# Product-key layer: ScalarE makes two of four one-hot chunks, inner products run a chunk ahead, key picks move forward

## What was changed

ScalarE makes the one-hot of u for chunks 1 and 3 (`hot_part`: a Square of iota minus u for each of 16 columns, then one Relu of 1 minus that), VectorE keeps chunks 0 and 2. `inner` of the next quarter stands before `gather_out` of this one in TensorE's queue, the first quarter of a tile's own inner products in that tile's last chunk. Key scores, picks, turn and copies stand a quarter of a tile earlier. TensorE reads the tile's tokens straight from `xT`, without ScalarE's staged copy. Left out below: semaphore names and the staging tile.

```diff
         hit = part(45056, 1024).bitcast(F16).rearrange("p (x c v r) -> p x c v r", x=2, c=GC // 4, r=4)
+        spare = splits[:].rearrange("p w s n -> p (w s n)")
+        hot = (part(22528, 2048).bitcast(F16).rearrange("p (c u) -> p c u", c=GC),
+               spare[:, 1024:3072].bitcast(F16).rearrange("p (c u) -> p c u", c=GC))
+        gap = (part(46080, 2048).bitcast(F16).rearrange("p (c u) -> p c u", c=GC),
+               spare[:, 3072:5120].bitcast(F16).rearrange("p (c u) -> p c u", c=GC))
+        minus_u = part(48128, 256).bitcast(F32).rearrange("p (x n) -> p x n", x=2)
         half_out = splits[:].rearrange("p w s n -> p (w s n)")[:, 0:512].bitcast(F32)
...
 
-            def stage_zt(t):
-
-                if not isinstance(t, int) or t >= 1:
-                    act.wait_ge(s_ready, t)
-                act.activation(zt, xT[:, bass.ts(t, P)], ACT.Copy).then_inc(zt_staged, 1)
-
             def pick_exp(t):
...
                                    scale=W_UNIT).then_inc(uvw_ready, 1)
+                    act.activation(minus_u[rows, x, :], src[rows, 0, rows], ACT.Copy, scale=-1.0).then_inc(uvw_ready, 1)
+
+            def hot_part(t, x, k):
+
+                g = 2 * k + 1
+                if t >= 1:
+                    act.wait_ge(g_made, 4 * (t - 1) + g + 1)
+                act.wait_ge(uvw_ready, 6 * t + 6)
+                for c in range(GC):
+                    last = act.activation(gap[k][:, c, :], iota_f[:], ACT.Square, bias=minus_u[:, x, GC * g + c:GC * g + c + 1])
+                last.then_inc(gap_made, 1)
+                act.wait_ge(gap_made, 2 * t + k + 1)
+                act.activation(hot[k], gap[k], ACT.Relu, scale=-1.0, bias=1.0).then_inc(hot_made, 1)
 
...
 
-            act.wait_ge(turned_out, 10)
-            stage_zt(0)
             take_a(1)
-            stage_zt(1)
             pick_exp(0)
             ln_root(8)
             put_picks(0, 0)
-
-            def tile(t, x, ahead):
-
-                if ahead == 2:
-                    stage_zt(t + 2)
+            hot_part(0, 0, 0)
+
+            def tile(t, x, more):
+
                 for g in range(4):
+                    if more and g == 3:
+                        put_picks(t + 1, 1 - x)
                     for y in range(2):
                         ge_part(t, x, g, y)
-                    if ahead and g == 2:
-                        pick_exp(t + 1)
-                if ahead:
-                    put_picks(t + 1, 1 - x)
+                    if g == 1:
+                        hot_part(t, x, 1)
+                        if more:
+                            pick_exp(t + 1)
+                if more:
+                    hot_part(t + 1, 1 - x, 0)
 
             for t in range(NT):
-                tile(t, t % 2, min(2, NT - 1 - t))
+                tile(t, t % 2, t < NT - 1)
 
...
             def key_scores(t, parts=(0, 1)):
-                if 0 in parts:
-                    pe.wait_ge(zt_staged, t + 1)
-                    if not isinstance(t, int) or t >= 1:
-                        pe.wait_ge(s_picked, t)
+                if 0 in parts and t >= 1:
+                    pe.wait_ge(s_picked, t)
                 for i in parts:
-                    pe.matmul(ps[:, i, :], zt, wf[:, i * QC:(i + 1) * QC], start=True, stop=False)
+                    pe.matmul(ps[:, i, :], xT[:, t * P:(t + 1) * P], wf[:, i * QC:(i + 1) * QC], start=True, stop=False)
                     last = pe.matmul(ps[:, i, :], ones3[:], bf3[:, i * QC:(i + 1) * QC], start=False, stop=True)
...
 
-                pe.wait_ge(a_made, 4 * t + g + 1)
+                if g % 2:
+                    pe.wait_ge(hot_made, 2 * t + g // 2 + 1)
+                else:
+                    pe.wait_ge(a_made, 2 * t + g // 2 + 1)
                 pe.wait_ge(b_made, 4 * t + g + 1)
...
                             rows = slice(HT * y, HT * y + HT)
-                            last = pe.matmul(g_ps[:, y, c * VL:(c + 1) * VL], onehot[rows, g % 2, cq, :, r],
+                            side_u = hot[g // 2][rows, c, :] if g % 2 else onehot[rows, g // 2, cq, :, r]
+                            last = pe.matmul(g_ps[:, y, c * VL:(c + 1) * VL], side_u,
                                              weigh[rows, g % 2, s, cq, :, r], start=s == 0, stop=s == 1)
...
                 for g in range(4):
-                    if back:
-                        inner(t - 1, g)
-                    if ahead == 2 and g >= 2:
-                        key_scores(t + 2, (g - 2,))
                     gates(t, g)
+                    if g == 3:
+                        inner(t, 0)
+                    elif back:
+                        inner(t - 1, g + 1)
+                    if ahead == 2 and g in (1, 2):
+                        key_scores(t + 2, (g - 1,))
                     if back:
                         gather_out(t - 1, g)
-                if ahead:
-                    turn_trip(t + 1)
+                    if ahead and g == 2:
+                        turn_trip(t + 1)
 
             pe.wait_ge(wu_in, 16)
             pe.wait_ge(bf_in, 16)
+            pe.wait_ge(turned_out, 10)
             key_scores(0)
...
             for q in range(4):
-                inner(NT - 1, q)
-                if q:
-                    gather_out(NT - 1, q - 1)
-            gather_out(NT - 1, 3)
+                if q < 3:
+                    inner(NT - 1, q + 1)
+                gather_out(NT - 1, q)
 
...
 
-                dve.wait_ge(uvw_ready, 4 * t + 4)
+                dve.wait_ge(uvw_ready, 6 * t + 6)
                 for y in range(2):
...
                     dve.wait_ge(g_made, 4 * t + g - 1)
-                dve.tensor_tensor(onehot[:, g % 2], iota_r[:].unsqueeze(1).broadcast_to([P, GC // 4, P, 4]),
-                                  four_wide(uv[:, x, 0, GC * g:GC * g + GC], P), ALU.is_equal).then_inc(a_made, 1)
+                if g % 2 == 0:
+                    dve.tensor_tensor(onehot[:, g // 2], iota_r[:].unsqueeze(1).broadcast_to([P, GC // 4, P, 4]),
+                                      four_wide(uv[:, x, 0, GC * g:GC * g + GC], P), ALU.is_equal).then_inc(a_made, 1)
                 dve.wait_ge(hit_made, 4 * t + g + 1)
...
 
-            def tile(t, x, back, more):
+            def tile(t, x, back):
 
                 n = t + 1
-                if more:
-                    key_max(n)
-                if back == 2:
-                    add_out(t - 2)
-                low_weights(t, x)
+                more = n < NT
                 for g in range(4):
                     onehots(t, x, g)
+                    if back == 2 and g == 0:
+                        add_out(t - 2)
                     if back:
                         gate_inner(t - 1, 1 - x, g)
-                    if more and g < 2:
-                        key_places(n, (g,))
+                    if more and g == 0:
+                        key_places(n)
                     if more and g == 1:
-                        pair_sums(n)
-                        pair_max(n)
+                        for step in (pair_sums, pair_max, pair_places, pair_sides):
+                            step(n)
                     if more and g == 2:
-                        pair_places(n)
-                        pair_sides(n)
-                    if more and g == 3:
                         for step in (match_keys, key_high, split_number, weights):
                             step(n)
+                    if more and g == 3:
+                        if n + 1 < NT:
+                            key_max(n + 1)
+                        low_weights(n, 1 - x)
 
...
             take_turned(5)
+            key_max(1)
+            low_weights(0, 0)
             for t in range(NT):
-                tile(t, t % 2, min(2, t), t < NT - 1)
+                tile(t, t % 2, min(2, t))
             add_out(NT - 2)
```

More of the change, by code:

```diff
@@ L190, in build_tower @@
         wsp = pick(128).bitcast(F16).rearrange("p (x g s c) -> p x g s c", x=2, g=4, s=2)
-        zt = pick(128)
         assert room[0] <= flat.shape[1]
@@ L253, in build_tower @@
             "attn1_done", "a_turned", "a_out", "wo_made"))
-        zt_staged, s_ready, s_picked, diff_done, pexp_done, trip_done, trip_turned, uvw_ready = (sem(x) for x in (
-            "zt_staged", "s_ready", "s_picked", "diff_done", "pexp_done", "trip_done", "trip_turned", "uvw_ready"))
+        s_ready, s_picked, diff_done, pexp_done, trip_done, trip_turned, uvw_ready = (sem(x) for x in (
+            "s_ready", "s_picked", "diff_done", "pexp_done", "trip_done", "trip_turned", "uvw_ready"))
         a_made, b_made, hit_made, g_made, ge_out, inner_ready, gr_done, acc_used, h_out = (sem(x) for x in (
@@ L258, in build_tower @@
         low_made = sem("low_made")
+        gap_made, hot_made = sem("gap_made"), sem("hot_made")
         pick_order, bf_split, bf_in = sem("pick_order"), sem("bf_split"), sem("bf_in")
```

## The computation

```python
q = (x @ Wq + bq).reshape(-1, N_HEADS, D_KEYS)          # 8 heads, 2 halves of 64
s1 = jnp.einsum('bhc,hnc->bhn', q1, keys[:, 0])         # 64 keys on each side
s2 = jnp.einsum('bhc,hnc->bhn', q2, keys[:, 1])
s1t, i1 = lax.top_k(s1, TOP_K)                          # TOP_K = 8
s2t, i2 = lax.top_k(s2, TOP_K)
all_scores = (s1t[..., :, None] + s2t[..., None, :])    # 64 pairs, the best 8 stay
all_idx = (i1[..., :, None] * N_KEYS + i2[..., None, :])
scores, best = lax.top_k(all_scores, TOP_K)
indices = jnp.take_along_axis(all_idx, best, axis=-1)   # of 4096 rows
inner = jnp.einsum('bd,bhkd->bhk', x, w_down[indices])
vals = jax.nn.relu(inner) * jax.nn.softmax(scores, axis=-1)
out = jnp.einsum('bhk,bhkd->bd', vals, w_up[indices])
```

## Baseline

| What | Number |
|---|---|
| profiled execution, its span | 1273.7 us, 1271.9 us |
| busy over the span: PE, DVE, ACT | 80%, 83%, 40% |
| 950 to 1000 us (two tiles, nearly): PE, DVE, ACT busy | 40.27, 46.48, 9.49 us |
| granted TensorE clock there; in 1250 to 1272 us | 0.91; 1.00 |
| key scores, L1007 and L1008, 14 tiles | 30.7 + 11.2 us of PE |
| turns of the picks, L1018, 15 tiles | 8.9 us of PE |

### Profiler output for the unedited kernel

One profiled execution on the slowest core, in us unless ns is written; L12 is line 12 of the kernel. 1 busy time (PEld: TensorE's weight loads), 2 busy tenths in 40 slices (PEclk: granted clock), 3 DMA queues, 4 the chain that ended last, 5 costly groups with the idle time before them and its releaser, 6 DMA issues.

```text
span 1271.9 us, 24693 instructions
## 1 busy us (share of the span) xinstructions
PE 1015.2 (80%) x9950; PEld 550.0 (43%) x9950; DVE 1060.0 (83%) x2774; ACT 509.4 (40%) x957; POOL 115.4 (9%) x86
## 2 busy tenths in 40 slices
PE   5666889888988774698888785588888888878888
PEld 3320222222221142312224232477777777767788
DVE  6689999999995038698998887999998998999974
ACT  3232787878788852101445661212121121211111
POOL 7120000000000020001551520000000000000000
PEclk8655999999999996555898886599998998998989
DMA  2937000000000200320000000000000000000000
GB/s 69 199 99 100 2 1 2 1 2 1 2 1 27 108 1 20 119 61 2 1 1 3 1 2 1 2 4 4 4 4 4 4 4 4 4 6 4 4 4 6
DMA packets 18130, 28.18 MB, mean 22 GB/s; under 512 B 5641, under 2 KB 8157, under 8 KB 17760
## 3 DMA queue, kind: packets, MB, share of 16 engines
q1 hardware_dynamic: 17408, 25.55, 8.3%
q0 software_dynamic: 608, 1.06, 0.3%
HBM read 15.81 MB, written 10.49 MB: 21 GB/s over the span
## 4 chain that ended last, share of the span: by engine, by line
DVE 46%; PE 36%; issue 8%; ACT 7%; POOL 1%; DMA 0%; ACTq 0%; DVEq 0%; POOLq 0%
PE ps L791 10%; DVE mhalf L1177 7%; DVE mhalf L1299 5%; PE ps L1050 5%; DVE big L1559 4%; PE ps L1041 4%; PE ps L769 4%; ACT probs L581 3%; DVE probs L1440 2%; DVE probs L1449 2%; DVE probs L1470 2%; DVE big L1543 2%; DVE big L1342 2%; DVE big L1549 2%; PE ps L1032 2%
## 5 line engine op out<-in xcount | busy, mean ns | idle before, releaser
L1177 DVE TENSOR_REDUCE mhalf<-ps 128x2 f32<-128x1024 f32 x256 | 301.0, 1219 | 33.2 <-PE ps L758 32.9
L665 ACT ACTIVATE big<-ps 128x512 f32<-128x512 f32 x128 | 69.5, 594 | 323.0 <-PE ps L1032 323.0
L758 PE MATMUL ps<-big 48*128 48x512 bf16 x512 | 157.1, 426 | 27.3 <-DVE mhalf L1177 26.3
L769 PE MATMUL ps<-big 51*128 51x512 bf16 x512 | 152.0, 388 | 21.2 <-ACT probs L581 11.8
L581 ACT ACTIVATE probs<-ps 128x512 f32<-128x512 f32 x256 | 137.9, 602 | 58.2 <-PE ps L769 56.9
L1050 PE MATMUL ps<-big 128*128 128x128 f32 x1024 | 148.2, 305 | 2.5
L1050 PEld LDWEIGHTS ps<-big 128*128 128x128 f32 x1024 | 135.6, 214 | 6.2 <-DVE big L1559 4.4
L1041 PE MATMUL ps<-xT,big 128*128 128x128 f32 x1024 | 133.0, 286 | 1.3 <-DVE big L1559 1.3
L1041 PEld LDWEIGHTS ps<-xT,big 128*128 128x128 f32 x1024 | 128.6, 204 | 1.5 <-DVE big L1559 1.5
L1032 PE MATMUL ps<-big 64*128 64x32 f16 x4096 | 79.8, 188 | 51.4 <-DVE big L1543 37.5
L769 PEld LDWEIGHTS ps<-big 51*128 51x128 bf16 x512 | 36.0, 94 | 176.5 <-ACT probs L581 73.4
(11 more groups left out here) (210 smaller groups left out, 1350.7 us busy)
## 6 DMA issues: line engine op xcount, KB each, us to landing
q_scr<-splits SPq DMA_DIRECT2D x12, 256.0 KB, 3.3
k_scr<-splits SPq DMA_DIRECT2D x12, 256.0 KB, 3.9
big<-q_scr SPq DMA_DIRECT2D x4, 768.0 KB, 7.3
big<-k_scr SPq DMA_DIRECT2D x4, 768.0 KB, 13.3
big<-L_ffn_w_down_in SPq DMA_DIRECT2D x1, 2048.0 KB, 7.6
big<-L_ffn_w_up_in SPq DMA_DIRECT2D x1, 2048.0 KB, 12.0
q_scr<-splits SPq DMA_DIRECT2D x12, 128.0 KB
k_scr<-splits SPq DMA_DIRECT2D x12, 128.0 KB
```

Source lines behind the costliest of these rows:

```text
L758: pe.matmul(ps[:, pair_banks(p)[par], :], QS[rows, u, x, qt * P:(qt + 1) * P], KS[rows, u, x, kh * QC:(kh + 1) * QC], start=True, stop=Tru ...
L769: pe.matmul(score_place(i), KS[rows, n, pr, kt * P:(kt + 1) * P], QS[rows, n, pr, qh * QC:(qh + 1) * QC], start=True, stop=True).then_inc( ...
L1177: dve.tensor_reduce(mhalf[:].rearrange("p (r c) k -> p r c k", r=2)[:, :, c, kh], ps[:, at:at + 2, :], X, ALU.max).then_inc(max_read, 1)
```

## Timing with the edit

The kernel now needs 3.9% less time.

The kernel now takes 1222.89 us (median of five runs, 1218.35 to 1228.57) against 1270.55 us before (five runs, 1269.86 to 1275.7): ratio 0.9611, interval [0.9578, 0.9644]. The profiled execution took 1228.57 us with a span of 1226.8 us.

The account below looks back on a forecast made before the run. VectorE and TensorE share the limit, with floors near 25 us a tile; 1 to 1.5 us of stall gives 26.3 us. Saving 3.2 us over 15 tiles, 48 us, gives 1222 us, 8 in 10 between 1206 and 1244.

Parts of the forecast that it names:

- tiles of 26.3 us: Product-key stage: floors near 25 us plus 1 to 1.5 us of stall, against about 29.5 us a tile before.
- the drop in VectorE's work: Product-key stage: VectorE's load falls from some 27.4 to about 25 us a tile, by 2.4 us.
- the drop in its standing: Product-key stage: VectorE's idle time in a tile falls from 2.1 to 1.3 us.
- its own sum over 15 tiles: Whole kernel: 3.2 us saved a tile over 15 tiles, 48 us; the tail gives little more.
- VectorE and TensorE both have a floor near 25 us a tile: Product-key stage: VectorE's load about 25 us a tile, TensorE's 24.6 us at full clock.
- two wide one-hots of 1.22 us, 2.4 us a tile, leave VectorE: VectorE's queue: two of four wide one-hots go, taking 2.4 us a tile off its load.
- inner products a chunk ahead remove VectorE's wait of 2.5 us a tile: VectorE's mostly single wait per tile for an inner product goes, about 2.5 us a tile.
- the earlier picks hide most of the turn and the copies at the edge: Tile's edge: picks a quarter earlier hide most of the turn and copy; no separate size given.
- ScalarE's chunk takes 6.7 us: ScalarE: sixteen squares at 310 ns and a Relu of 1.8 us, 6.7 us a chunk, 13.5 a tile.
- 1 to 1.5 us of stall stays, on the path through ScalarE's queue: Turn, copies, eviction, chunk, next eviction: about 10.3 us against 10.5 us of TensorE work, leaving 1 to 1.5 us stall.
- The rival in the prediction: ScalarE's chunk takes 9 us or more, evictions and one-hots hold TensorE, tile 31 us, 1293 us; slower given 0.05.

## Review

### Why the prediction was right, and where its steps were off

The prediction was 1222 us (1206 to 1244), from tiles of 26.3 us instead of 29.5; 1222.89 us was measured, with tiles of 25.81 us instead of 29.49.

The main cause: VectorE's own queue sets the tile, and it now runs almost without a stand. Its work fell from 27.14 to 25.06 us a tile, its standing from 2.35 to 0.75 us, 2.08 + 1.60 = 3.68 us. With all four wide one-hots put back on VectorE and the rest of the change kept, the kernel took 1245.4 us (0.9772 of the time before), VectorE was busy 98.4% of the time and a tile took 27.63 us.

The mechanism was right. That the time came within 1 us is luck. The prediction had the drop in VectorE's work too large (2.4 us a tile for 2.08) and the drop in its standing too small (from 2.1 to 1.3 us, for 2.35 to 0.75), which left its tile 0.5 us too long; by its own sum over 15 tiles the measured tile would have given 1270.55 - 15 x 3.68 = 1215 us. In the two profiled executions 6.1 us of the difference went to code that the change doesn't touch, and what follows the last picks grew from 42.2 to 43.7 us (the last reciprocal of the picks starts at 1229.73 of 1271.9 us and at 1183.09 of 1226.8).

Each point of the prediction:

- That VectorE and TensorE both have a floor near 25 us a tile. Right for VectorE, 25.06 us, and it is VectorE's that holds. TensorE was busy 46.20 of 50 us, 23.8 us a tile; the prediction's 24.6 us for it at full clock was too high, as the picks' move alone had three tiles with a granted clock of 1.00 in which TensorE was busy 23.4 us.
- That two wide one-hots of 1.22 us, 2.4 us a tile, leave VectorE. This term of the sum was mis-sized: putting them back lengthened the tile by 1.82 us. An instruction that needs the one just ahead of it now stands right behind it, 0.51 us from start to start, with a gap of 0.10 us, where the wide one-hot had filled the gap; with it, it was 1.47 us, so that each adds 0.96 us.
- That inner products a chunk ahead remove VectorE's wait of 2.5 us a tile. In the steady tiles the wait was 1.9 us (13.1 us in 200 us, seven tiles); the 2.5 came from a total that held the kernel's ends too. The wait did go, but it was no gain by itself: with the lead alone VectorE stood 0.8 us a tile for the copies of the picks at the tile's edge, and the kernel took 1265.34 us, 0.9907 of the time before. With the picks moved alone it took 1265.79 us (0.9896), and VectorE still stood 2.7 to 3.0 us in four tiles where TensorE's granted clock was 0.84 to 0.89, against 0.4 us where it was 1.00. Only with both was VectorE's stand down to 0.45 us (0.9772). What the lead adds is thus cover for late products, whatever made them late. How much of the old wait was the clock, which was 0.89 to 0.94 in the tiles before, and how much the order of the queue, was not separated.
- That the earlier picks hide most of the turn and the copies at the edge. Right, and it is the largest part once the others are there: with the picks back late the changed kernel took 1260.43 us (0.9871), 2.69 us more a tile, 2.6 us of it as VectorE's waits for copies, key scores and an inner product.
- That ScalarE's chunk takes 6.7 us. Right: 4.78 us for sixteen squares and 1.91 us for the Relu.
- That 1 to 1.5 us of stall stays, on the path through ScalarE's queue. This step failed. The eviction behind a chunk ended at 962.35 us (961.28 + 1.07), and the next gates began at 965.07, when TensorE came free; TensorE's listed waits ahead of the gates are for VectorE, none for ScalarE. The stand that is left, 0.75 us, is VectorE's: 13 short gaps between its own instructions in a tile, 0.58 us, and one wait of 0.8 us for a product in 200 us.

The three parts need each other. Alone they shorten the tile by 0.94 (chunks), 0.29 (picks) and 0.84 us (inner products), 2.07 us in all; together by 3.68 us. With ScalarE's chunks alone VectorE's work fell by 1.99 us a tile and 1.05 us of that came back as longer waits for inner products, 1265.32 us in all (0.9927): half of the work taken from VectorE ahead of a wait only lengthened the wait. The prediction took each part at its full worth, which came near for all three at once and would have been far off for each alone.

The rival in the prediction, ScalarE's chunk holding up evictions until the tile grows, did not come up: ScalarE was busy 36.78 of 50 us. How much longer its chunk could be was not tried.

### What to carry to other kernels

Keep an account of the busiest engine's tile as work and stands, and look up what each stand waits for: a cut in work ahead of a wait can come back at the wait, as half of it did here. Where two engines feed each other in in-order queues, look for what stands in front of the product that the other side waits for (here the turn of the next tile's picks), and let products run a step ahead across it; that also covers products that are late because the clock fell. Size a removed instruction by the start of the next one with and without it, not by its duration.

### What the runs showed of the hardware

On VectorE a wait for the instruction just ahead costs time that an instruction in between hides. In the profile after, a small one-hot of 0.42 us was followed after 0.33 us by a wide one-hot, which doesn't wait for it, and one of 0.41 us after 0.51 us by the weighing, which does. The Trainium skill, in "VectorE: DVE Perf Modes", section "The DRAIN you can't avoid", says of eight copies that a semaphore after each costs nothing extra; here the wait on the instruction just ahead left a gap of 0.10 us, so this finding doesn't carry over to this pair.

ScalarE's squares of 128 columns start 0.30 us apart (4.78 us for 16) though each shows 394 ns: they overlap, and the count of instructions, not the columns, makes most of the cost, as the Relu does 2048 columns in 1.91 us. The Trainium skill, in "VectorE: DVE Perf Modes", section "The TRN2 errata — SBUF-src ops pay a fixed extra latency per instruction", gives ScalarE 224 cycles plus one per column at 1.2 GHz; an estimate from that is 0.29 us and 1.89 us, and the trace agrees with it in the squares' spacing (not in the 394 ns) and in the Relu's time.

At most edges of a tile in the kernels that kept the late picks, TensorE's products behind a stand of 2.57 to 3.83 us took 3.0 to 3.8 us instead of 2.05 us. In the changed kernel the stand ahead of the gates is 0.85 us, and behind it the products took 3.33 us in one tile and 2.05 us in the next. The windows view of the two places (DVE busy is the fourth time in a row, the granted clock the third number from the end):

```profile
906.00:912.00 6.00, 5.06 (x84) 4.99 (x85) 5.87 (x38) 4.82 (x10) 0.00 (x0) 0.73 0.06 16
932.00:938.00 6.00, 5.09 (x96) 4.82 (x96) 5.86 (x37) 4.56 (x9) 0.00 (x0) 1.00 0.06 15
```

The granted clock was 0.73 at the one and 1.00 at the other, so the length of the stand alone didn't decide it here; and VectorE was as busy at both, so the slow products no longer cost it anything. Over 900 to 1100 us the granted clock was 0.92 in the kernel before and 0.97 after.
